# Another order of work inside the slots of a software-pipelined layer stack

**Profiler page.** The page is one execution under the profiler, slowest core; times in us unless marked ns, Lnnn a source line. Parts: engine busy times, 40 slices in busy tenths (PEclk is TensorE's granted clock), DMA queues, the critical chain, the costliest instruction groups (busy, mean ns, idle before and its releaser), DMA issues. The chain is left out here.

```text
span 3274.3 us, 95297 instructions; the slowest of 8 cores (3246.8 to 3274.3 us)
## 1 busy us (share of the span) xinstructions
PE 2792.1 (85%) x39408; PEld 1876.9 (57%) x39408; DVE 2122.0 (65%) x3947; ACT 1693.9 (52%) x3013; POOL 1415.4 (43%) x1532
## 2 busy tenths in 40 slices
PE   6986899898989987899878888989898779858985
PEld 2444677666767764243356666766676534435773
DVE  5744776777777762977267777777777377254535
ACT  3354566666666652255556666666666434412221
POOL 1004766676776651000086767676766200022310
PEclk9897988999999996699879999999999889977876
DMA  1003222222222221000032223222322120010000
GB/s 49 2 2 97 61 67 75 66 76 79 75 73 74 61 61 44 1 2 1 32 92 62 73 69 84 77 82 64 90 54 61 42 65 1 5 63 7 2 2 7
DMA packets 88725, 163.48 MB, mean 50 GB/s; under 512 B 21092, under 2 KB 23599, under 8 KB 86888
## 3 DMA queue, kind: packets, MB, share of 16 engines
q1 hardware_dynamic: 88296, 157.40, 16.9%
HBM read 55.84 MB, written 0.52 MB: 17 GB/s over the span
## 5 line engine op out<-in xcount | busy, mean ns | idle before, releaser
L694 POOL TENSOR_TENSOR f_t<-f_t 128x512 f32<-128x512 f32 x384 | 489.6, 1275 | 396.3 <-DVE f_t L560 395.5
L1338 ACT ACTIVATE h_e<-banks 128x1024 f32<-128x1024 f32 (+1 forms) x288 | 281.7, 978 | 319.3 <-PE banks L1240 231.6
L708 POOL TENSOR_TENSOR f_qn<-f_t,f_rn 128x512 f32<-128x512 f32 x384 | 400.6, 1044 | 16.0
L1355 DVE TENSOR_REDUCE h_nm<-banks 128x1 f32<-128x512 f32 (+3 forms) x640 | 359.1, 603 | 69.6 <-PE banks L1278 42.3
L291 PE MATMUL banks<-c_ident,f_qn 128*128 128x128 f32 x1536 | 252.9, 289 | 103.1 <-ACT f_pt L464 92.4
L578 DVE TENSOR_REDUCE f_nm<-banks 128x8 f32<-128x512 f32 x192 | 132.4, 690 | 321.4 <-PE banks L309 321.2
L451 ACT COPY f_vt<-banks 128x512 f32<-128x512 f32 x192 | 112.9, 588 | 414.3 <-PE banks L284 413.8
L557 DVE TENSOR_TENSOR f_t<-banks,f_lt 128x512 f32<-128x512 f32 x384 | 259.9, 677 | 33.6 <-ACT f_sq L434 17.5
L291 PEld LDWEIGHTS banks<-c_ident,f_qn 128*128 128x128 f32 x1536 | 166.0, 143 | 200.9 <-issue 121.7
L1278 PE MATMUL banks<-h_ks,h_qs 128*128 128x512 bf16 (+3 forms) x640 | 244.8, 402 | 29.2 <-DVE h_nm L1355 15.4
L560 DVE TENSOR_TENSOR f_t<-banks,f_lt 128x512 f32<-128x512 f32 x384 | 261.3, 681 | 0.0
(11 more groups left out here) (256 smaller groups left out, 6034.6 us busy)
## 6 DMA issues: line engine op xcount, KB each, us to landing
f_v<-f_vt SPq DMA_DIRECT2D x576, 128.0 KB, 2.4
f_v<-f_vt SPq DMA_DIRECT2D x384, 64.0 KB, 2.0
f_wraw<-in_f_wa SPq DMA_DIRECT2D x60, 256.0 KB, 3.0
f_w<-in_f_w SPq DMA_DIRECT2D x12, 533.0 KB, 4.2
f_wo<-in_f_wo SPq DMA_DIRECT2D x12, 512.0 KB, 7.2
h_stack<-in_h_stack SPq DMA_DIRECT2D x3, 1536.0 KB, 8.5
f_k<-in_f_wa SPq DMA_DIRECT2D x2, 1536.0 KB, 7.8
h_tab<-in_h_tab SPq DMA_DIRECT2D x2, 1024.0 KB, 6.6
```

What stands on the lines that cost most here:

```text
L694: nc.gpsimd.tensor_tensor(T3[:, n % 3, :], T1[:, n % 2, :], T2[:, n % 2, :], ALU.add).then_inc(S["t3_done"], 1)
L708: nc.gpsimd.tensor_tensor(QN[:, m % 2, :].rearrange("p (h d) -> p h d", d=DH), T3[:, m % 3, :].rearrange("p (h d) -> p h d", d=DH), RN[:, ...
L1338: nc.scalar.activation(E[:, n % EBUF, :, :, c0:FT], ps[:, :, :, c0:FT], ACT.Exp, scale=scale).then_inc(S["exp_done"], 1)
L1355: nc.vector.tensor_reduce(out=NM[:, cq % 2, k, qt, h:h + 1], in_=ps[:, 0:w], axis=AX, op=ALU.max, negate=True).then_inc(S["job_done"], 1)
```

**Timings so far.**

| what | value |
|---|---|
| time, median of three runs | 3264.12 us |
| time of the profiled execution | 3276.38 us |
| span of its slowest core | 3274.3 us (cores from 3246.8 us) |
| busy on that core: TensorE matmul | 2792.1 us (85%) |
| VectorE | 2122.0 us (65%) |
| ScalarE | 1693.9 us (52%) |
| GpSimd | 1415.4 us (43%) |
| TensorE busy share, 700 to 1200 us, in a stack | 89.13% to 89.56% in each 100 us |
| granted TensorE clock in that stretch | 1.00 of full speed |

**Computes.**

```python
def attn_layer(x, Wqkv, qs, ksc, Wo):            # 16 heads of 64, windows of 32
    q, k, v = jnp.split(x @ Wqkv, 3, -1)
    q, k, v = (sh(q), sh(k), sh(v))
    q = l2norm(q) * qs
    k = l2norm(k) * ksc
    q = q * cos * scale + rotate_half(q) * sin * scale
    k = k * cos * inv + rotate_half(k) * sin * inv
    out = local_attention(q, k, v)               # own window and the one before, softmax
    return out.transpose(0, 2, 1, 3).reshape(b, n, INNER) @ Wo

def ffn_layer(x, g, bln, W1, b1, W2, b2):
    mu = x.mean(-1, keepdims=True)
    var = ((x - mu) ** 2).mean(-1, keepdims=True)
    xn = (x - mu) / jnp.sqrt(var + 1e-05) * g + bln
    a, gate = jnp.split(xn @ W1 + b1, 2, -1)
    return a * jax.nn.gelu(gate, approximate=False) @ W2 + b2

for i in range(DEPTH):                           # DEPTH = 6
    x = attn_layer(shift_tokens(x), ...) + x
    x = ffn_layer(shift_tokens(x), ...) + x
```

**Modification.** Scores and values move to the start of a TensorE slot, and query and key transposes to its end, behind the output projection and the feed-forward part. Value rows run one slot later, weight transposes one slot earlier, and gates, gated and down one slot earlier. ScalarE's list is reordered and its gelu split in three; VectorE's rotations come first in a slot; GpSimd scales weights one slot earlier, at the end of its list for attention. The waits on `TURN_PS` follow the new order.

```diff
-NORM_AT, TURN_AT, VALUES_AT, SCORES_AT, PT_AT, OUT_AT = 2, 3, 4, 8, 11, 15
-MEAN_AT, GATES_AT, GATED_AT, DOWN_AT = 20, 25, 26, 27
+NORM_AT, TURN_AT, VALUES_AT, SCORES_AT, PT_AT, PV_AT, OUT_AT = 2, 3, 5, 8, 10, 11, 15
+MEAN_AT, GATES_AT, GATED_AT, DOWN_AT = 20, 24, 25, 26
...
         def turn_free(eng, n, second):
-            if second and value_job(n) is not None:
-                eng.wait_ge(S["vev_done"], value_job(n) + 1)
-            elif second and group_job(n, PT_AT) is not None:
-                eng.wait_ge(S["ptev_done"], group_job(n, PT_AT) + 1)
-            elif 0 <= n - 1 - TURN_AT < BLOCKS:
-                eng.wait_ge(S["qkev_done"], n - TURN_AT)
...
+            for slot in range(n, n - 4, -1):
+                if slot < n and 0 <= slot - TURN_AT < BLOCKS:
+                    return eng.wait_ge(S["qkev_done"], slot - TURN_AT + 1)
+                if (slot < n or second) and value_job(slot) is not None:
+                    return eng.wait_ge(S["vev_done"], value_job(slot) + 1)
+                if (slot < n or second) and group_job(slot, PT_AT) is not None:
+                    return eng.wait_ge(S["ptev_done"], group_job(slot, PT_AT) + 1)
...
                 for n in range(SLOTS):          # TensorE
+                    if group_job(n, SCORES_AT) is not None:
+                        scores(group_job(n, SCORES_AT))
+                    if group_job(n, PV_AT) is not None:
+                        values(group_job(n, PV_AT))
                     if value_job(n) is not None:
                         value_rows(n, value_job(n))
                     if group_job(n, PT_AT) is not None:
                         turn_weights(n, group_job(n, PT_AT))
                     if n + 1 < BLOCKS:
                         project(n + 1)
-                    if group_job(n, SCORES_AT) is not None:
-                        scores(group_job(n, SCORES_AT))
-                    if 0 <= n - TURN_AT < BLOCKS:
-                        turn_queries_keys(n, n - TURN_AT)
                     k, q = divmod(n - OUT_AT, 4)
                     if q == 0 and 0 <= k < STEPS:
                         out_project(k)
...
-                    if group_job(n, PT_AT) is not None:
-                        values(group_job(n, PT_AT))
+                    if 0 <= n - TURN_AT < BLOCKS:
+                        turn_queries_keys(n, n - TURN_AT)
...
                 for n in range(SLOTS):          # ScalarE
-                    for what, at in ((rstd, MEAN_AT + 2), (gelu, GATES_AT + 1)):
-                        j, q = divmod(n - at, 8)
-                        if q == 0 and 0 <= j < STEPS // 2:
-                            what(j)
+                    j, q = divmod(n - GATES_AT - 1, 8)
+                    hidden_at = j if q == 0 and 0 <= j < STEPS // 2 else None
                     if group_job(n, SCORES_AT + 1) is not None:
                         weigh(group_job(n, SCORES_AT + 1))
...
+                    if group_job(n, 2) is not None:
+                        inverse_norms(group_job(n, 2))
+                    if hidden_at is not None:
+                        gelu(hidden_at, 0)
+                    k, q = divmod(n - PV_AT - 2, 4)
+                    if q == 0 and 0 <= k < STEPS:
+                        keep_outputs(k)
                     if value_job(n) is not None:
                         keep_values(value_job(n))
                     if group_job(n, PT_AT) is not None:
                         keep_weights(group_job(n, PT_AT))
-                    if group_job(n, 2) is not None:
-                        inverse_norms(group_job(n, 2))
+                    if hidden_at is not None:
+                        gelu(hidden_at, 1)
                     if n + 1 < BLOCKS:
                         squares(n + 1)
                     j, q = divmod(n - MEAN_AT - 1, 8)
                     if q == 0 and 0 <= j < STEPS // 2:
                         squared_rest(j)
...
+                    if hidden_at is not None:
+                        gelu(hidden_at, 2)
                     if 0 <= n - TURN_AT < BLOCKS:
                         keep_queries_keys(n - TURN_AT)
-                    k, q = divmod(n - PT_AT - 3, 4)
-                    if q == 0 and 0 <= k < STEPS:
-                        keep_outputs(k)
...
                 for n in range(SLOTS):          # VectorE
                     if n == 0:
                         stage_input(0)
+                    if n < BLOCKS:
+                        rotate(n)
                     k, q = divmod(n - OUT_AT - 1, 4)
                     if q == 0 and 0 <= k < STEPS:
                         add_attention(k)
...
                     if n < BLOCKS:
-                        rotate(n)
                         norms(n)
...
                 for n in range(SLOTS):          # GpSimd
-                    if group_job(n, SCORES_AT + 2) is not None:
-                        normal_weights(group_job(n, SCORES_AT + 2))
                     if n < BLOCKS:
                         add_rotated(n)
...
                     if 0 <= n - NORM_AT < BLOCKS:
                         normalise(n - NORM_AT)
+                    if group_job(n, SCORES_AT + 1) is not None:
+                        normal_weights(group_job(n, SCORES_AT + 1))
```

More of the change, by code:

```diff
@@ L186, in turn_free @@
         def turn_free(eng, n, second):
-            if second and value_job(n) is not None:
-                eng.wait_ge(S["vev_done"], value_job(n) + 1)
-            elif second and group_job(n, PT_AT) is not None:
-                eng.wait_ge(S["ptev_done"], group_job(n, PT_AT) + 1)
-            elif 0 <= n - 1 - TURN_AT < BLOCKS:
-                eng.wait_ge(S["qkev_done"], n - TURN_AT)
[L195 to L200, removed]
+            for slot in range(n, n - 4, -1):
[5 more added lines that the diff above has]
+                    return eng.wait_ge(S["ptev_done"], group_job(slot, PT_AT) + 1)
+        SLOTS = BLOCKS + DOWN_AT + 3
         with nc.Block() as block:
@@ L348, in out_project @@
                         pe.wait_ge(S["y_done"], 2 * k)
-                    left = (4 * k + OUT_AT - GATED_AT - 1) // 8 + 1
+                    left = (4 * k + OUT_AT - GATED_AT) // 8 + 1
                     if left > 0:
@@ L487, in shifted_rest, with gelu @@
                     nc.scalar.activation(XN[:, :], XC[:, :], ACT.Identity, bias=CC[:, j // CHUNKS % 2, 1:2]).then_inc(S["xn_done"], 1)
[L489 to L495, removed]
+                def gelu(j, f):
+                    n = FCH[f][1]
+                    if f == 0:
+                        act.wait_ge(S["g_ps"], j + 1)
+                    nc.scalar.activation(GL[0:n, f, :], hidden(f), ACT.Gelu,
+                                         bias=CC[0:n, j // CHUNKS % 2, 5 + f:6 + f]).then_inc(S["gl_done"], 1)
+                    if f == 2:
+                        nc.scalar.preload_act_table_set(LN_EXP)
                 nc.scalar.preload_act_table_set(LN_EXP)
@@ L501, in _ @@
                 for n in range(SLOTS):
-                    for what, at in ((rstd, MEAN_AT + 2), (gelu, GATES_AT + 1)):
-                        j, q = divmod(n - at, 8)
-                        if q == 0 and 0 <= j < STEPS // 2:
-                            what(j)
+                    j, q = divmod(n - GATES_AT - 1, 8)
+                    hidden_at = j if q == 0 and 0 <= j < STEPS // 2 else None
                     if group_job(n, SCORES_AT + 1) is not None:
                         weigh(group_job(n, SCORES_AT + 1))
+                    j, q = divmod(n - MEAN_AT - 2, 8)
+                    if q == 0 and 0 <= j < STEPS // 2:
+                        rstd(j)
+                    j, q = divmod(n - MEAN_AT - 3, 8)
+                    if q == 0 and 0 <= j < STEPS // 2:
+                        shifted_rest(j)
+                    if group_job(n, 2) is not None:
[5 more added lines that the diff above has]
+                        keep_outputs(k)
                     if value_job(n) is not None:
@@ L518, in _ @@
                         squared_rest(j)
-                    j, q = divmod(n - MEAN_AT - 3, 8)
-                    if q == 0 and 0 <= j < STEPS // 2:
-                        shifted_rest(j)
+                    if hidden_at is not None:
+                        gelu(hidden_at, 2)
                     if 0 <= n - TURN_AT < BLOCKS:
                         keep_queries_keys(n - TURN_AT)
-                    k, q = divmod(n - PT_AT - 3, 4)
-                    if q == 0 and 0 <= k < STEPS:
-                        keep_outputs(k)
                     if split_piece(n) is not None:
```

**Forecast.** TensorE was taken to bound the layer stacks, busy some 89%. Per round 4.0 us of bank waits go and 3.6 us of new waits come; 0.4 us over 48 rounds gains 19 us: 3245 us, range 3180 to 3305.

**Effect.** The kernel now needs 11.1% more time.

The changed kernel took 3626.49 us, the median of four runs (3618.75 to 3647.27), beside 3270.1 us for the kernel before in the same comparison: 1.1111 times as long, with a 95% interval of 1.1044 to 1.1178. That is some 360 us more, or 7.5 us for each of the 48 rounds of eight slots. In some executions, whatever the kernel, one half of the chip ran at a lower clock and took some per cent longer; all ratios leave these out, and where a profiled execution was such a one, a core of the other half is read.

The account below looks back on a forecast made before the run.

Parts of the forecast that it names:

- the waits for the shared PSUM bank go away: TensorE before query, key and weight transposes: 193 us, 4.0 us a round, mostly vanish; near 0.2 us a round remains.
- the gated halves would wait 2.6 to 3.4 us a round: TensorE, now ahead of query and key transposes: third gelu piece takes ScalarE 5.4 to 6.2 us, only 2.7 us filled.
- the 3.6 us taken for the round: New TensorE waits at gated halves and variance matmul, 3.6 to 4.6 us a round, taken as 3.6 for overlapped ScalarE starts.
- VectorE's earlier rotations shorten a chain that TensorE rarely waits for: VectorE's rotations, now first in a slot: claimed to shorten a chain TensorE seldom waits on; no size given.
- The variance wait: TensorE's variance matmul directly after the projection waits for ScalarE's squares and squared rest: about 1 us a round.
- The strongest way to the other side: ScalarE comes late into these slots, the two new waits reach 4.8 us a round, near 3302 us; chance of slower 0.25.

**Why the prediction was wrong.**

The forecast was 3245 us, a gain of 19 us, in a range from 3180 to 3305 us; 3626.49 us were measured. The main cause is that the new order makes TensorE wait 6.6 us for ScalarE in every round of eight slots, and that TensorE's clock falls behind those waits. 3.6 us stand ahead of the variance matmul, where ScalarE is itself held up by VectorE and GpSimd; 3.0 us stand ahead of the gated halves, where ScalarE works without a gap but has too many passes to do first. Two places in the order make it, and each was shown by changing it alone: building the rotary tables one slot earlier on GpSimd brought the kernel to 3400.6 us, moving the query and key transposes back ahead of the feed-forward part brought it to 3435.6 us, and both together to 3227.7 us, 1.4% faster than before the change (0.8 to 2.1%). Which of the other moves gives this 1.4% was not taken apart.

**That the waits for the shared PSUM bank go away** (193 us, 4.0 us a round, less 0.2) was right: 25.5 us were left before the transposes.

**That the gated halves would wait 2.6 to 3.4 us a round** for the third gelu piece was right too: 143.8 us in 48 times, 3.0 us each. That sum went through ScalarE's list in its new order, pass by pass. (Its own terms, 5.4 to 6.2 us less 2.73, give 2.7 to 3.5, and the 3.6 us taken for the round left out the 0.2 that remain of the old waits; such slips come to 0.3 us a round, 14 us in all.)

**The step that failed first: "VectorE's earlier rotations shorten a chain that TensorE rarely waits for".** They lengthened it. The rotation of a step's first block needs a table that GpSimd builds; the change put the weight scaling, which waits for VectorE's own sums, ahead of that table in GpSimd's list, and put the rotation at the head of VectorE's. VectorE stood 289.5 us for tables, before 8.5. All its later work of the slot came late, with it ScalarE's weighing (139.2 us in 48 waits for VectorE, 61.2 us with the tables built one slot earlier), and behind the weighing the copies and squares. With the rotations alone put back behind VectorE's feed-forward work the kernel took 3412.3 us. The diff showed both moves, but GpSimd's list was never followed against VectorE's. The Trainium skill's page "PSUM — Partial Sum Buffer", section "Engine vs sequencer instructions", states that the queues of ScalarE, VectorE and GpSimd are strictly first in, first out. This trace agrees: in the round from 786 to 799 us the wide output copy, the value copy, the squares and the squared rest, which did not need the late scores, stood behind the weighing, which did.

**The variance wait was mis-sized for that reason.** The 1 us of the forecast counted squares and squared rest as if ScalarE were free when the projection ended; it measured 173.4 us in 48 times, 3.6 us each. With the tables built one slot earlier 2.2 us were left, so even then ScalarE came later than the forecast took it.

**The strongest way to the other side was named, but priced too low.** It had ScalarE late and the two waits at 4.8 us a round, for 3302 us; they were 6.6 us, and the longer matmuls were not in it at all.

**The term that was missing is the clock.** The sum priced a wait at its own length; since no matmul was added or dropped, it took the matmuls' time as unchanged. Of the 342.4 us by which the profiled span grew, 167.7 are idle time of TensorE and 174.7 are the same 39,408 matmuls taking longer. After a wait of 3.63 us the granted clock was 0.50 for 10 us, from 1.6 us after the wait's end. Filling most of the two waits with dummy matmuls, whose results nothing uses, left the table waits as they were (286.4 us on the core read) and still took the kernel from 1.1111 to 1.0519 of the time before, about 194 us. The Trainium skill's page "TensorE: Matmul & The Clock Gate", Part 1, "What's actually happening", puts it as "the default state is throttled, and activity releases the throttle", with a full and a half clock; the stretches at 1.00 and 0.50 here agree. A stretch at half clock began during or within 5 us after 43 of the 48 variance waits and 34 of the 48 gated ones. What is not settled is why one wait costs the clock and another does not: of the 26 gated waits of 2.9 us, 14 were followed by such a stretch and 12 were not.

**What to carry to other kernels.**

When an in-order engine's list is reordered, follow each moved item to the items that it now stands ahead of, on every engine: the costly one here was a 0.64 us table, three steps away from the matmul that waited. The two new waits of TensorE cost, by an estimate from these rows, about one and a half times their length (317.2 us of waiting, and 174.7 us of longer matmuls). Short ones did not: with the tables early and the transposes back, 110.3 us of waits of at most 2.1 us stood beside at most 20 us of longer matmuls on any core. So price a long wait above its length, or fill it with matmuls. And where a later stage needs a slow chain, put independent work between the chain's start and its use, as the transposes were ahead of the variance and gated matmuls.

**What was not expected of the hardware.**

Adding 1008 dummy matmuls (an identity matrix times itself, 2016 instructions) to the changed kernel made it about 194 us faster, with a mean granted clock of 0.916 to 0.926 instead of 0.848 to 0.857. VectorE's waits for tables were much the same (286.4 and 289.5 us); what differed was what TensorE did in its own waits.

Waits of the same sum also went with different clocks. With the transposes alone moved back, TensorE's waits for value copies and gelu pieces came to 178.4 us in 129 times, the longest 4.9 us, and the mean clocks of the compared runs were 0.878 to 0.893. In the kernel before, the waits for the shared bank were 181.3 us in 287 times, the longest 2.2 us, with mean clocks of 0.908 to 0.920. That the length of the single wait makes this difference fits both, but was not tested by itself, and it is not all: waits of the same 2.9 us ahead of the gated halves went with a fall of the clock in 14 cases and without one in 12.
